# A DLRM tower on one core: gathered rows in a ring of eight units, and layer 2 with samples on the partitions

### What is the reference?

```python
e = jnp.stack([tbl_0[ids[:, 0]], ..., tbl_25[ids[:, 25]]], axis=1)     # 512 samples, 26 rows of 128
combined = jnp.concatenate([dense[:, None, :], e], axis=1)              # 27 features
interactions = jnp.einsum('bfd,bgd->bfg', combined, combined)
z = jnp.concatenate([dense, interactions[:, iu, ju]], axis=1)           # 351 pairs, iu < ju
h = jnp.concatenate([z, dense], axis=1)                                 # 607 columns
h = jnp.maximum(h @ W_top1 + b_top1, 0.0)                               # 512
h = jnp.maximum(h @ W_top2 + b_top2, 0.0)                               # 256
y = h @ W_top3                                                          # (512, 1)
```

### Which lines change?

`rows` shrinks from 16 units to a ring of 8: before the gathers of unit 8 + u GpSimd now waits until unit u was transposed, which for u = 0 to 6 is the end of step 5 + u. The rings of tables and ids grow to 6 each. The dense features are loaded after the tables instead of in their midst, and the later ids after table 3's load; SyncE waits for the first table before its third step's loads. The clearing of `pairs` and the sum that finds the later rows move into VectorE's steps. Layer 2 takes the hidden values as stationary operand and the weights as moving one, so that samples lie on the partitions; VectorE adds the bias, and in one instruction takes the maximum with 0, multiplies by layer 3's weights and sums. The four columns of results are turned to rows by one matmul with the identity, copied once and stored once.

```diff
-    table_ring, ids_ring = 3, 4
+    table_ring, ids_ring, unit_ring = 6, 6, 8
-        rows = sbuf("rows", [P, units, GROUPS, dim])
+        rows = sbuf("rows", [P, unit_ring, GROUPS, dim])
...
                 for n, (of, first, count) in enumerate(STEPS):
+                    if n == 2:
+                        sp.wait_ge(hot_in[0], 16)
...
-                    if n == 1:
+                    if n == 3:
                         sp.dma_start(ids_sb[:, 2:, :], ids[:, 2:, :]).then_inc(ids_in, 16)
-                    if n == 2:
-                        sp.dma_start(whole_t[:, 0, :], dense_t).then_inc(dense_in, 16)
+                sp.dma_start(whole_t[:, 0, :], dense_t).then_inc(dense_in, 16)
...
+                sp.dma_start(last_rows_sb[:, :, :], last_rows.broadcast_to([P, 2, hidden2])).then_inc(weights_in, 16)
...
                     for h in range(UNITS_PER_TILE):
+                        u = UNITS_PER_TILE * t + h
+                        if unit_ring <= u < unit_ring + EARLY:
+                            pool.wait_ge(step_used, [n for n, early in TURN_EARLY.items() if early == u - unit_ring][0] + 1)
+                        elif u >= unit_ring + EARLY:
+                            pool.wait_ge(turned, u - unit_ring - EARLY + 1)
                         for m in range(GROUPS):
...
                 def layer1_relu(t, at):
+                    if t >= 1:
+                        act.wait_ge(layer2_done, t)
...
+                    if n == 3 and c == 0:
+                        find_other_rows()
+                    if n == n_steps - 1 and c in (1, 4):
+                        nc.vector.memset(pairs[:, c // 4, :, :, :], 0.0).then_inc(start_zeroed, 1)
...
+                def score(t):
+                    dve.wait_ge(layer2_done, t + 1)
+                    nc.vector.tensor_tensor(biased2[:, t % 2, :], layer2_at[t % 2], last_rows_sb[:, 0, :], ALU.add).then_inc(layer2_biased, 1)
+                    dve.wait_ge(layer2_biased, t + 1)
+                    nc.vector.scalar_tensor_tensor(weighed2[:, t % 2, :], biased2[:, t % 2, :], 0.0, last_rows_sb[:, 1, :], ALU.max, ALU.mult,
+                                                   accum_out=y_columns[:, t:t + 1]).then_inc(y_out, 1)
...
-                        last = nc.tensor.transpose(out, rows[:, u, m, :], ident[:, :])
+                        last = nc.tensor.transpose(out, rows[:, u % unit_ring, m, :], ident[:, :])
...
-                def layer2(t, at, parts=range(n2)):
-                    pe.wait_ge(layer1_out, (t + 1) * n1)
+                def layer2(t):
                     if t >= 1:
-                        pe.wait_ge(y_out, t)
-                    for m in parts:
-                        for i in range(n1):
-                            last = nc.tensor.matmul(at[m], w2_sb[:, i, m * P:(m + 1) * P],
-                                                    hidden1_t[:, i, :], start=(i == 0), stop=(i == n1 - 1))
+                        pe.wait_ge(layer2_biased, t)
+                    for i in range(n1):
...
+                        last = nc.tensor.matmul(layer2_at[t % 2], hidden1_t[:, i, :], w2_sb[:, i, :],
+                                                start=(i == 0), stop=(i == n1 - 1))
+                    last.then_inc(layer2_done, 1)
...
-                layer3(2, layer3_at, 3 * n2, 0)
-                layer3(tiles - 1, last_layer3_at, tiles * n2 - 1, 1)
+                layer2(tiles - 1)
+                pe.wait_ge(y_out, tiles)
+                nc.tensor.matmul(y_rows_at, y_columns[:, :], ident[:, :], start=True, stop=True).then_inc(y_turned, 1)
```

More of the change, by code:

```diff
@@ L81, in pieces_through, with dlrm_program @@
     return sum(first + count <= sample for first, count in PIECES)
-def dlrm_program(nc, ids, gathered_tables, hot_ids, hot_tables, dense_t, w_pairs, w_again, w2, columns, late_rows, y):
+def dlrm_program(nc, ids, gathered_tables, hot_ids, hot_tables, dense_t, w_pairs, w_again, w2, columns, last_rows, late_rows, y):
     dim, batch = dense_t.shape
@@ L119, in dlrm_program @@
         w2_sb = sbuf("w2_sb", [P, n1, hidden2])
-        columns_sb = sbuf("columns_sb", [P, n1 + n2 + n2])
-        b1_sb, b2_sb, w3_sb = columns_sb[:, 0:n1], columns_sb[:, n1:n1 + n2], columns_sb[:, n1 + n2:n1 + 2 * n2]
+        b1_sb = sbuf("b1_sb", [P, n1])
+        last_rows_sb = sbuf("last_rows_sb", [P, 2, hidden2])
         hidden1_t = sbuf("hidden1_t", [P, n1, P])
-        hidden2_t = sbuf("hidden2_t", [P, 2, n2, P])
-        y_row = sbuf("y_row", [1, batch])
+        biased2 = sbuf("biased2", [P, 2, hidden2])
+        weighed2 = sbuf("weighed2", [P, 2, hidden2])
+        y_columns = sbuf("y_columns", [P, tiles])
+        y_rows = sbuf("y_rows", [tiles, P])
         ident = sbuf("ident", [P, P])
@@ L160, in dlrm_program @@
         layer1_done, layer1_out = sem("layer1_done"), sem("layer1_out")
-        layer2_done, layer2_out, layer2_out_dve = sem("layer2_done"), sem("layer2_out"), sem("layer2_out_dve")
-        layer3_done, y_out, y_stored = sem("layer3_done"), sem("y_out"), sem("y_stored")
-        n_pair_loads, n_other_loads = 2, 3
+        layer2_done, layer2_biased = sem("layer2_done"), sem("layer2_biased")
+        y_out, y_turned, y_copied, y_stored = sem("y_out"), sem("y_turned"), sem("y_copied"), sem("y_stored")
+        n_pair_loads, n_other_loads = 2, 4
         slots = features_t[:, :, :].rearrange("p b s -> p s b")
@@ L232, in dlrm_program @@
         layer1_at = [layer1_ps[:, m * P:(m + 1) * P] for m in range(n1)]
[L233 to L240, removed]
+        layer2_at = [layer2_ps[:, h * hidden2:(h + 1) * hidden2] for h in range(2)]
+        spare = gram_ps[:, 1, quads // 2:quads // 2 + 2, :].rearrange("p q c -> p (q c)")
+        last_layer1_at = [layer1_ps[:, 0:P], turn_ps[:, 0, 0:P], turn_ps[:, 1, 0:P], spare]
+        y_rows_at = layer1_ps[0:tiles, P:2 * P]
         def table_of(n):
@@ L245, in table_of @@
             return hot_tables[:, at:at + count * dim]
-        y_line = y.rearrange("(o b) c -> o (b c)", o=1)
         with nc.Block() as block:
@@ L282, in join_dense @@
                         at += rows * parts
-                sp.wait_ge(start_zeroed, 2)
+                sp.wait_ge(start_zeroed, 3)
                 join_dense(0)
@@ L290, in _ @@
                     join_dense(t + 2)
[L291 to L295, removed]
+                sp.wait_ge(y_copied, 1)
+                sp.dma_start(y.rearrange("(t p) o -> t (p o)", p=P), y_rows[:, :]).then_inc(y_stored, 16)
+                sp.wait_ge(y_stored, 16)
             @block.gpsimd
@@ L308, in _ @@
                     for h in range(UNITS_PER_TILE):
+                        u = UNITS_PER_TILE * t + h
[3 more added lines that the diff above has]
+                            pool.wait_ge(turned, u - unit_ring - EARLY + 1)
                         for m in range(GROUPS):
                             at = h * GROUPS + m
-                            pool.indirect_dma_start(rows[:, UNITS_PER_TILE * t + h, m, :], None, gathered_tables,
+                            pool.indirect_dma_start(rows[:, u % unit_ring, m, :], None, gathered_tables,
                                                     bass.IndirectOffsetOnAxis(ap=row_at[:, t, at:at + 1], axis=0)
@@ L319, in _ @@
                 act.dma_start(table_sb[:, 1, :], table_of(1)).then_inc(hot_in[1], 16)
-                act.dma_start(columns_sb[:, :], columns).then_inc(weights_in, 16)
+                act.dma_start(b1_sb[:, :], columns).then_inc(weights_in, 16)
                 act.dma_start(late_sb[:, :], late_rows).then_inc(weights_in, 16)
@@ L449, in layer1_relu @@
                         nc.scalar.activation(hidden1_t[:, m, :], at[m], ACT.Relu, bias=b1_sb[:, m:m + 1]).then_inc(layer1_out, 1)
-                def layer2_relu(t, at, parts=range(n2)):
-                    act.wait_ge(layer2_done, t + 1)
-                    for m in parts:
[L454 to L458, removed]
                 act.wait_ge(weights_in, 16 * n_other_loads)
@@ L468, in _ @@
                 place_unit(10)
-                layer2_relu(0, layer2_at)
                 pairs_of_act(4)
                 place_unit(11)
-                results(0, layer3_at)
                 layer1_relu(1, layer1_at)
@@ L477, in _ @@
                 pairs_of_act(5, (1,))
-                layer2_relu(1, layer2_at)
                 pairs_of_act(6, (0,))
@@ L481, in _ @@
                 pairs_of_act(6, (1,))
-                results(1, layer3_at)
                 pairs_of_act(7, (0,))
@@ L486, in _ @@
                 pairs_of_act(8)
-                layer2_relu(2, layer2_at)
                 layer1_relu(tiles - 1, last_layer1_at)
-                layer2_relu(tiles - 1, last_layer2_at, range(n2 - 1))
-                results(2, layer3_at)
-                results(tiles - 1, last_layer3_at)
+                act.wait_ge(y_turned, 1)
+                act.copy(y_rows[:, :], y_rows_at).then_inc(y_copied, 1)
             @block.vector
@@ L497, in _, with find_other_rows @@
```

(55 more changed lines are left out.)

### What did one profiled run look like?

How to read it: one execution, slowest core, us unless ns; L and a number is a source line. 1 busy time by engine, 2 the same in 40 slices (tenths; PEclk the granted TensorE clock), 3 DMA queues, 4 the chain that set the end, 5 groups by cost and what they waited for, 6 DMA issues and landing times. The chain is left out here.

```text
span 168.6 us, 2617 instructions
## 1 busy us (share of the span) xinstructions
PE 102.1 (61%) x960; PEld 80.9 (48%) x960; DVE 81.5 (48%) x195; ACT 83.9 (50%) x192; POOL 63.8 (38%) x72
## 2 busy tenths in 40 slices
PE   6866594004811000000093799999976999999895
PEld 2344362003500000000062578778966998989793
DVE  4794692003600000000161399999499597679800
ACT  3663950006200000000170699999799596897832
POOL 3777777777777777777720000000000000000000
PEclk9999999655795555555559579999999999999999
DMA  5889848511171211212115208960000000000000
GB/s 129 302 244 263 317 92 251 185 49 47 55 237 50 62 47 48 61 47 59 50 35 110 76 4 235 424 181 0 4 4 0 9 17 0 11 10 4 0 0 0
DMA packets 7418, 15.68 MB, mean 93 GB/s; under 512 B 2155, under 2 KB 3438, under 8 KB 7150
## 3 DMA queue, kind: packets, MB, share of 16 engines
q1 hardware_dynamic: 4782, 10.66, 20.0%
q0 software_dynamic: 2048, 4.20, 8.1%
q10 hardware_dynamic: 576, 0.66, 1.6%
HBM read 15.51 MB, written 0.00 MB: 92 GB/s over the span
## 5 line engine op out<-in xcount | busy, mean ns | idle before, releaser
L311 POOL DMA_INDIRECT rows<-in_gathered_tables,row_at x64 | 62.9, 982 | 21.4 <-issue 19.2
L700 PE MATMUL gram_ps<-one_hot,table_hi 128*128 128x512 f32 x84 | 38.0, 453 | 52.8 <-issue 37.4
L530 DVE TENSOR_SCALAR one_hot<-hot_ids_sb,row_ids 128x512 fp32r<-128x512 int32 x74 | 31.6, 483 | 58.6 <-remote 56.6
L700 PEld LDWEIGHTS gram_ps<-one_hot,table_hi 128*128 128x128 f32 x84 | 17.8, 212 | 62.9 <-issue 42.3
L388 ACT COPY features_t<-gram_ps 128x256 f32<-128x256 f32 (+2 forms) x11 | 6.3, 591 | 66.4 <-remote 62.8
L702 PE MATMUL gram_ps<-one_hot,table_lo 128*128 128x512 f32 x84 | 35.9, 428 | 3.5 <-issue 3.5
L553 DVE COPY pairs<-gram_ps 27x128 f32<-27x128 f32 (+3 forms) x76 | 25.4, 335 | 7.7 <-PE gram_ps L639 6.7
L439 ACT COPY pairs<-gram_ps 27x128 f32<-27x128 f32 (+3 forms) x68 | 22.7, 333 | 3.1 <-PE gram_ps L639 2.2
L702 PEld LDWEIGHTS gram_ps<-one_hot,table_lo 128*128 128x128 f32 x84 | 17.8, 211 | 6.1 <-issue 3.2
L639 PE MATMUL gram_ps<-features_t 128*59 128x56 f32 x512 | 15.6, 219 | 1.1 <-DVE pairs L553 0.9
L639 PEld LDWEIGHTS gram_ps<-features_t 128*59 128x59 f32 x512 | 14.7, 134 | 2.3 <-issue 1.9
(11 more groups left out here) (47 smaller groups left out, 69.0 us busy)
## 6 DMA issues: line engine op xcount, KB each, us to landing
table_sb<-in_hot_tables SPq DMA_DIRECT2D x9, 512.0 KB, 6.6
hot_ids_sb<-in_hot_ids SPq DMA_DIRECT2D x10, 256.0 KB, 4.9
rows<-in_gathered_tables,row_at POOLq DMA_INDIRECT x64
w_pairs_sb<-in_w_pairs SPq DMA_DIRECT2D x1, 1024.0 KB, 8.6
w_again_sb<-in_w_again SPq DMA_DIRECT2D x1, 1024.0 KB, 11.1
table_sb<-in_hot_tables ACTq DMA_DIRECT2D x1, 512.0 KB
w_sb<-in_w SPq DMA_DIRECT2D x1, 512.0 KB
whole_t<-in_dense_t SPq DMA_DIRECT2D x1, 256.0 KB
```

What stands on the lines that cost most here:

```text
L311: pool.indirect_dma_start(rows[:, UNITS_PER_TILE * t + h, m, :], None, gathered_tables, bass.IndirectOffsetOnAxis(ap=row_at[:, t, at:at + ...
L530: nc.vector.tensor_scalar(one_hot_at(i), hot_ids_sb[:, of % ids_ring, :], row_id(n, c), None, ALU.is_equal).then_inc(one_hot_dve, 1)
L700: nc.tensor.matmul(hot_bank(of), table_hi[:, n % 3, own], one_hot_at(i), start=(begins and c == 0), stop=False)
```

### What were the times without the change?

| | before |
|---|---|
| median of 3 runs | 170.68 us (170.58 to 173.53) |
| profiled execution, its own time | 170.44 us |
| its span in the trace | 168.6 us |
| busy TensorE (PE), of the span | 102.1 us, 61% |
| busy VectorE (DVE) | 81.5 us, 48% |
| busy ScalarE (ACT) | 83.9 us, 50% |
| busy GpSimd (POOL) | 63.8 us, 38% |
| 64 gathers on GpSimd | 62.9 us, 982 ns each |
| mean granted TensorE clock | 0.828 |

### What happened to the run time?

Change in run time: -12.2%.

| | before | after |
|---|---|---|
| median | 170.48 us (168.89 to 173.64, 10 runs) | 149.36 us (148.28 to 154.15, 10 runs) |
| ratio | | 0.8777, 95% interval 0.874 to 0.8814 |
| profiled execution, own time | 170.44 us | 149.05 us |
| its span | 168.6 us | 147.2 us |
| mean granted TensorE clock | 0.828 | 0.884 |

Runs that took over 1.5% more than the shortest of their kernel (three before, one after) count in the medians and not in the ratio.

The account below looks back on a forecast made before the run. Where the change acts, the prediction took no engine's work to bound the kernel, but TensorE's signals held back by the gather stream. Sum: 170.7 - 31.8 + 14 - 1 = 152 us, range 136 to 169.

Parts of the forecast that it names:

- The removed hole: TensorE's idle stretch before step 6, while GpSimd issues gathers: the pause should remove it, minus 31.8 us.
- the first hole: Earlier stretch near 27 to 39 us: claimed to stay, since the gathers aren't paused there.
- What is given back: Seven steps up to the turn of unit 7, each lengthened if signals wait for a gather burst: plus 14 us.
- some 20: Us given back if each step's signal is held for its whole burst: seven steps at 7 to 8 us, not 4.
- bound of 137 us for a full overlap: Kernel time if gather bursts and steps overlapped fully, so that the 31.8 us hole went: about 137 us.
- The rest: Layer 3's matmuls replaced by tail operations, claimed to come out even; deeper table rings, perhaps 1 us off.
- minus 1 us for the deeper table rings: Early steps: deeper table rings were claimed to take perhaps 1 us off.
- The strongest counter-case: Engines progress only while GpSimd is silent; 32 later gathers, 40 us, merely spread out; ends at 172 us; no separate chance.

### Why was the prediction right, and where its terms were not?

**The main cause.** The change was forecast at 152 us (136 to 169) and took 149.36 us against 170.48. The gain comes from GpSimd stopping its stream of gathers, as was forecast. With GpSimd's new waits alone, added to the kernel before, the kernel took 146.53 us (145.6 to 148.1) where the kernel before took 169.61; with everything of the change but those waits and the larger rings it took 169.35 (167.91 to 170.96). The gathers, issued every 1.25 us without a break, make TensorE's signals late and slow TensorE itself. The lookup of the small tables goes in 12 steps (0 to 11) of up to 16 matmuls each, and a hole is a stretch in which TensorE stands still or nearly so. Step 4's last matmul began at 26.75 us in the kernel before and took 0.40; ScalarE and VectorE, whose next instructions waited for that step and no later one, went on at 83.6. In the kernel after, that matmul ended at 24.0 us and the two went on at 49.3, after GpSimd's last gather before its pause had ended at 45.6.

**Was it the stream, and not a place in the program?** Yes. With only the first half of the gathers issued and TensorE's matmuls unchanged, step 6 began 2.2 us after step 5 instead of 31.8, ScalarE and VectorE were released 2.7 us after the last gather's end, and the kernel took 125.41 us (one run). With a break of 4.0 us in which GpSimd cleared a scratch tile and waited for nobody, the release came at 49.38 us as well. The load of the DMA engines doesn't explain it: they were busy for 96% of the time in the hole that the pause ended in the kernel after, for 27% with the waits alone, and it ended within 0.4 us of the same time.

**The removed hole, predicted as minus 31.8 us.** TensorE's step 6 began at 50.18 instead of 84.42 us, that is 34.2 us earlier. But the terms differ: TensorE's hole before it was 11.8 us instead of 31.8 (20.0 us less), and step 5 had ended at 38.4 instead of 52.6 us (14.2 us less). The prediction held that the first hole, between steps 4 and 5, would stay as it was. It was shorter, 5.1 us on VectorE instead of 13.1. This is no effect that can be credited to the change: kernels with the same instructions until 45 us had VectorE released from the first hole at 28.7 us (waits alone), 30.2 (one pause) and 35.3 us (a cleared tile as the break). What is steady is the end of the second hole, before step 6: it lay between 49.8 and 50.3 us in the four kernels that paused the gathers for the first time after 32. And without a pause an early start is lost: the kernel with everything but the waits and the larger rings had ended step 6 at 43.3 us, and after two more holes went on only at 94.9. So it is right to credit the pause with the whole 34.2 us, by its end, though the hole that the prediction priced at 31.8 went only in part.

**What is given back, predicted as plus 14 us.** From the start of step 6 to VectorE's first copy of pair products it took 48.65 us instead of 36.65, so 12.0 us are given back. The size was right and the place wrong, so that part of the hit is luck. The prediction put it between the steps, at 7 to 8 us a step instead of 4; for seven steps that is 21 to 28 us, of which it took "about half" of "some 20", but 14. (Half of 20 is 10, which would have given 148 us. In the same way its bound of 137 us for a full overlap is 138.9, or 137.9 with its last term.) Steps 6 to 11 took 29.9 us in the kernel after, 5.0 us each, against 34.2 before, with 20 gathers running beside them. The loss is a new hole in the pair products: VectorE waited 16.9 us, until 98.83, beside the last 16 gathers, which come without a break, and went on 3.1 us after the last of them had ended. The kernel before with four short breaks in the first half of its gathers alone, 151.80 us, shows the same at full size: no hole in the steps, and then a wait of 40.0 us beside the last 32 gathers.

**The rest, predicted as even and minus 1 us.** From the end of the last merge of pair columns to the end of the chain the kernel took 7.27 us (138.35 to 145.62) against 7.11 before (159.92 to 167.03). At the end stand two VectorE operations of 0.44 and 0.42 us, a matmul of 0.40 and a copy of 0.26 us, where layer 3 had taken 0.53 and 0.61 us. The minus 1 us for the deeper table rings cannot be seen: without them, the waits alone gave the whole gain. Step 4 did end earlier in the kernel after, at 24.0 us against 25.5 to 27.6 in the kernels with the old rings, but the hole's end is set by the gathers, and there the advantage is lost. The spans add up: 34.2 less, 12.0 and 0.9 more (pair stage to end, 48.4 against 47.5 us) make 21.3 of the 21.4 us.

**The strongest counter-case, 172 us** (progress only while GpSimd is silent): half of it is real. It holds in a long unbroken stretch: in the kernel after TensorE began 68 matmuls in the 17.5 us up to 98.49 us, and 31 in the 1.76 us from there. It does not hold where GpSimd had just stopped and then gone on in step with TensorE: 12 gathers in a row from 56.7 to 73.1 us cost next to nothing. With a single pause, 19 in a row from 50.0 us on opened no hole in the run whose trace was taken.

**What stays open.** What carries the late signals and why gathers disturb it isn't shown in these traces, and no run parted GpSimd's issuing of the gathers from their transfers. The trace models the ends of matmuls, so it doesn't tell either whether the signal was late or the last write before it. Signals also came through while the stream went on: in the kernel before step 3's came at 39.3 us, 16.2 us late, and with everything but the waits and the larger rings step 5's at 56.9, 25.3 us late. That something is queued and drained is an inference: the release came 2.7 us after the last gather when little had piled up, and 5.5 and 7.2 us after it where TensorE had crept through a long stretch, but 3.1 us in the pair products of the kernel after. A single wait gave times from 146.2 to 157.6 us and a break that waits for nobody 151.7 to 167.3, while the full set of waits gave 145.6 to 148.1; what decides in a run whether a hole opens again wasn't found.

### What carries over to other kernels?

When several engines stop together, and the one that all wait for had long done the work, look at what another engine issues in that time: here a stream of indirect DMAs from GpSimd, with the DMA engines 18% busy in the long hole. Break such a stream, and tie each burst to the progress of the engine that it disturbs: a ring of buffers does that. It isn't free (the last gather began at 94.8 instead of 84.5 us, and 12.0 us of the gain were given back), but the same kernel without these waits, which aren't needed when there is room for all rows, and with the smaller table rings, took 169.35 us instead of 149.36. Put the breaks where the other engines need signals: with breaks in the first half alone a hole of 40 us opened in the second.

### What did the runs show of the hardware that was not expected?

- A TensorE signal came 56.4 us late (matmul ended at 27.15, released at 83.55 us) while 45 gathers were issued beside it. With a break in the gathers from 45.8 to 49.8 us the same signal came at 49.36 us, 22 us late, and with breaks of 2.0 to 2.2 us after every 8 gathers it was 1.1 us late.
- TensorE is slowed also where it waits for nothing that the trace shows: pair products one to four at a time with gaps of up to 1.9 us, against 31 in 1.76 us once the gathers had ended.
- The gathers themselves take longer while the others work. In the kernel after, for the stretches of 56 to 74 us, where all engines ran, and of 79 to 97 us, in the hole (ns shortest/median/longest, first and last start):

```profile
L318 POOL DMA_INDIRECT rows<-in_gathered_tables,row_at x12: 947/1084/1252, 56.7 to 72.2; - x12
```

```profile
L318 POOL DMA_INDIRECT rows<-in_gathered_tables,row_at x14: 940/944/1772, 77.7 to 94.8; - x14
```

  The median gather took 1,084 ns in the first and 944 ns in the second. A stream that nobody disturbs is the faster one, so a hole may keep itself open; that is a guess from these two rows and was not tried.

- Identical instructions up to 45 us gave a first hole that ended anywhere from 28.7 to 39.4 us (four kernels, one trace each), so its length in one trace isn't to be read as a property of a kernel.
